# The mixture's last three blocks of rows: scattered by DMA, or added to the tokens by TensorE with 0/1 matrices

### Which function is being tuned?

```python
h   = rmsnorm(x, ln2_w)
s   = sigmoid(h @ Wr)                                # 896 x 32
top = the 8 largest of (s + expert_bias) per token
w   = s at those 8, divided by their sum
y   = sum over the 8 of w * ((silu(h @ Wg[e]) * (h @ Wu[e])) @ Wd[e])
y  += (silu(h @ Wsg) * (h @ Wsu)) @ Wsd              # one shared expert
x   = x + y
```

### Which lines change?

The last three blocks (69 to 71) are not scattered. ScalarE writes a high part of their result (type fp32r, from PSUM), VectorE the rest as a low part. VectorE builds, during blocks 7 to 13, a 0/1 matrix for each of the three blocks and each of the seven tiles of tokens (row p, column t is 1 where row p of the block belongs to token t). After the shared expert's last tile TensorE multiplies them: for each tile of tokens three blocks times two parts, 42 matmuls in all, into a bank for each tile; for the last two tiles this goes on top of the shared expert's product in its bank. VectorE adds a bank to x. `TAIL` falls from 10 to 7, so that four blocks (65 to 68) go to the even sums alone. Both even sums are now loaded by SyncE. The high and low parts take the space of the ring's sixth place: all loads now go to place r % 5, and for a rank without tokens `ends`, the number of blocks that a load five ranks later waits for, is now 72, where it was 0.

```diff
-TAIL = 10
+LAST = 3
+NSC = NBLK - LAST
+TAIL = 7
...
-        ring = sb("ring", [P, (RING + 1) * EW])
+        ring = sb("ring", [P, RING * EW])
+        y_hi = sb("y_hi", [P, LAST, D], F32R)
+        y_lo = sb("y_lo", [P, LAST, D], F32R)
...
+        def load_even(sp):
+            for i in range(2):
+                sp.wait_ge(summed[i], 16 * pairs_in(0, NBLK))
             for h in range(LOADS):
                 to = min(2 * h + 2, NT)
-                e.dma_start(into[:, 2 * h:to, :],
...
+                sp.wait_ge(odd_done, to)
+                for i, into, arrived in ((0, y, early_in[h]), (1, x2, late_in[h])):
+                    sp.dma_start(into[:, 2 * h:to, :],
...
             for r in range(E_MOE):
                 if r >= RING:
                     last = sp.value_load(ends[0:1, r - RING:r - RING + 1], min_val=0, max_val=NBLK)
                 expert = sp.value_load(order[0:1, r:r + 1], min_val=0, max_val=E_MOE - 1)
-                at = sp.value_load(slots_at[0:1, r:r + 1], min_val=0, max_val=RING * EW)
                 if r:
                     sp.wait_ge(ring_in, 16 * r)
                 if r >= RING:
                     sp.wait_ge(dn_done, last + FRONT)
-                sp.dma_start(ring[:, bass.ds(at, EW)], w_dram[bass.ds(expert, 1)].squeeze(0)).then_inc(ring_in, 16)
+                sp.dma_start(ring[:, r % RING * EW:(r % RING + 1) * EW], w_dram[bass.ds(expert, 1)].squeeze(0)).then_inc(ring_in, 16)
             sp.wait_ge(ring_in, 16 * E_MOE)
-            sp.wait_ge(odd_done, NT)
-            load_even(sp, 0, y, early_in)
+            load_even(sp)
...
-                if n:
+                if 1 <= n <= NSC:
                     scatter(n - 1)
-            scatter(NBLK - 1)
...
+            def last_high(n):
+                act.wait_ge(dn_done, FRONT + n + 1)
+                act.activation(y_hi[:, n - NSC, :], ps_d[(FRONT + n) % 2][:, :], ACT.Copy).then_inc(y_hi_done, 1)
...
-                dve.tensor_scalar(to_slot[:, :], ps_used[0:1, :], float(EW), None, ALU.mult).then_inc(tab_step, 1)
+                dve.tensor_scalar(never[:, :], ps_ends[0:1, :], 0.5, 2.0 * NBLK, ALU.is_lt, ALU.mult).then_inc(tab_step, 1)
...
-                dve.tensor_scalar(ends[:, :], ps_ends[0:1, :], 0.5, 0.25, ALU.mult, ALU.add).then_inc(tabs_done, 1)
...
+                dve.tensor_tensor(ended_row[:, :], ps_ends[0:1, :], never[:, :], ALU.add).then_inc(tab_step, 1)
...
+                dve.tensor_scalar(ends[:, :], ended_row[:, :], 0.5, 0.25, ALU.mult, ALU.add).then_inc(tabs_done, 1)
...
+            def last_low(n):
+                dve.wait_ge(y_hi_done, n - NSC + 1)
+                dve.tensor_tensor(y_lo[:, n - NSC, :], ps_d[(FRONT + n) % 2][:, :], y_hi[:, n - NSC, :].bitcast(F32),
+                                  ALU.subtract).then_inc(yb_done, 1)
+
+            def one_hot(l, k):
+                dve.tensor_scalar(hot(l, k), last_count[:, :], last_at[:, l, k:k + 1], None, ALU.is_equal
+                                  ).then_inc(hot_done, 1)
...
             def add_last(b):
-                dve.wait_ge(late_in[b // 2], 16)
-                dve.wait_ge(first_sum, b + 1)
-                dve.tensor_tensor(x[:, b, :], x[:, b, :], x2[:, b, :], ALU.add).then_inc(total_sum, 1)
+                dve.wait_ge(hot_mm, b + 1)
                 dve.wait_ge(total_sum, b + 1)
+                dve.tensor_tensor(x[:, b, :], last_bank[b][:, :], x[:, b, :], ALU.add).then_inc(add_done, 1)
+                dve.wait_ge(add_done, FRONT + b + 1)
                 dve.bn_stats(g.stats[:, b, :], x[:, b, :])
...
+            def last_blocks(k):
+                for l in range(LAST):
+                    for part in (y_hi, y_lo):
+                        o = pe.matmul(last_bank[k][:, :], hot(l, k), part[:, l, :],
+                                      start=(l == 0 and part is y_hi and k < FRONT),
+                                      stop=(l == LAST - 1 and part is y_lo))
+                o.then_inc(hot_mm, 1)
```

More of the change, by code:

```diff
@@ L70 @@
 for _name, _w in (("count", max(P, NHC)), ("before", P), ("steps", 2 * E_MOE), ("halves", T // HP), ("token", NT), ("spare", 1),
-                  ("id", 2), ("own", E_MOE)):
+                  ("id", 2)):
     MCONSTS[_name] = (_at, _w)
@@ L1930, in moe @@
         y = sb("y", [P, NT, D])
+        hT_at = (nc.sbuf_base + 31) // 32 * 32
         hT = sb("hT", [P, KC, T])
         shared = sb("shared", [P, EW])
-        ring = sb("ring", [P, (RING + 1) * EW])
+        ring = sb("ring", [P, RING * EW])
+        y_hi = sb("y_hi", [P, LAST, D], F32R)
+        y_lo = sb("y_lo", [P, LAST, D], F32R)
         mv = sb("mv", [P, NT, 2])
@@ L1961, in moe @@
         ends = sb("ends", [1, E_MOE], I32)
-        to_slot = sb("to_slot", [1, E_MOE])
-        slots_at = sb("slots_at", [1, E_MOE], I32)
+        never = sb("never", [1, E_MOE])
+        ended_row = sb("ended_row", [1, E_MOE])
         upper_at = (nc.sbuf_base + 31) // 32 * 32
@@ L1977, in moe, with hot @@
         aT = sb("aT", [P, 2, NC, P])
+        last_count = sb("last_count", [P, P])
+        last_idx = sb("last_idx", [P, LAST])
+        last_at = sb("last_at", [P, LAST, NT])
+        hot_front = nc.alloc_sbuf_tensor_at(f"{name}_hot_front", [P, KC, T], F32R, offset=hT_at)
+        hot_back = sb("hot_back", [P, LAST, (NT - FRONT) * P], F32R)
+        def hot(l, k):
+            if k < FRONT:
+                return hot_front[:, l, tile(k)]
+            return hot_back[:, l, tile(k - FRONT)]
         ps_n, ps_r = g.bank[0:4], g.bank[4:6]
@@ L1981, in moe, with unit_bank @@
         ps_c, ps_l = g.bank[5], g.bank[7]
+        def unit_bank(b):
+            return 3 + (NBLK + b) % 2
         ps_pos = ps_c[:, 0:NT * E_MOE].rearrange("p (b e) -> p b e", b=NT)
@@ L1990, in moe @@
         ps_ends = g.bank[6][0:2, 192:192 + E_MOE]
-        ps_used = g.bank[6][0:2, 224:224 + E_MOE]
+        last_bank = [g.bank[i] for i in (7, 5, 6, 0, 1, unit_bank(FRONT), unit_bank(FRONT + 1))]
         halves = (slice(0, HP), slice(HP, P))
@@ L2013, in moe @@
         (bt_done, bT_done, yb_done, upper_done) = map(sem, ("bt", "bT", "yb", "upper"))
+        (count_in, y_hi_done, hot_done, hot_mm) = map(sem, ("count_in", "y_hi", "hot", "hot_mm"))
         (tab_step, rank_mm, tab_mm, tabs_done, ob_done, row_done, first_sum, total_sum) = map(sem, (
@@ L2025, in pairs_in @@
         def pairs_in(at, n):
-            return sum(sums_of(m) == at for m in range(n))
-        def load_even(e, i, into, arrived):
-            e.wait_ge(summed[i], 16 * pairs_in(0, NBLK))
+            return sum(sums_of(m) == at for m in range(min(n, NSC)))
+        def load_even(sp):
+            for i in range(2):
+                sp.wait_ge(summed[i], 16 * pairs_in(0, NBLK))
             for h in range(LOADS):
                 to = min(2 * h + 2, NT)
-                e.dma_start(into[:, 2 * h:to, :],
-                            sums_dram[i][2 * h * P:to * P, :].rearrange("(b s) d -> s b d", s=P)
-                            ).then_inc(arrived[h], 16)
+                sp.wait_ge(odd_done, to)
+                for i, into, arrived in ((0, y, early_in[h]), (1, x2, late_in[h])):
+                    sp.dma_start(into[:, 2 * h:to, :],
+                                 sums_dram[i][2 * h * P:to * P, :].rearrange("(b s) d -> s b d", s=P)).then_inc(arrived, 16)
         def unit_of(b):
@@ L2049, in _ @@
             sp.dma_start(shared[:, :], w_dram[E_MOE]).then_inc(shared_in, 16)
+            sp.dma_start(last_count[:, :], consts_dram[:, MCONSTS["count"][0]:MCONSTS["count"][0] + P]).then_inc(count_in, 16)
             sp.wait_ge(zero_set, 1)
@@ L2059, in _ @@
             sp.dma_start(rows_dram[0:T, D:HR].rearrange("(b s) e -> s b e", b=NT), score[:, :, :]).then_inc(share_set, 16)
-            sp.wait_ge(tabs_done, 4)
+            sp.wait_ge(tabs_done, 3)
             for r in range(E_MOE):
@@ L2107, in _ @@
                 gather(n)
+            pool.wait_ge(idx_done, 5)
             for n in range(NBLK):
@@ L2184, in load_odd @@
                     act.dma_start(into[:, :, :], sums_dram[i][0:T, :].rearrange("(b s) d -> s b d", b=NT)).then_inc(odd_in, 16)
+            def last_high(n):
+                act.wait_ge(dn_done, FRONT + n + 1)
+                act.activation(y_hi[:, n - NSC, :], ps_d[(FRONT + n) % 2][:, :], ACT.Copy).then_inc(y_hi_done, 1)
             collect_a(3)
-            act.wait_ge(tabs_done, 4)
+            act.wait_ge(tabs_done, 3)
             act.wait_ge(list_done, NT)
@@ L2202, in _ @@
                 silu_of(FRONT + n)
+                if n - 1 >= NSC:
+                    last_high(n - 1)
                 if 1 <= n < NBLK - 1:
@@ L2208, in _ @@
                     load_odd()
+            last_high(NBLK - 1)
             silu_of(unit_of(FRONT))
+            silu_of(unit_of(FRONT + 1))
             collect_a(unit_of(FRONT))
-            silu_of(unit_of(FRONT + 1))
-            act.wait_ge(odd_done, NT)
-            load_even(act, 1, x2, late_in)
             collect_a(unit_of(FRONT + 1))
```

(65 more changed lines are left out.)

### What did one profiled run look like?

One profiled execution on the slowest core, in us unless ns is written; L12 is line 12 of the kernel. 1 busy time (PEld: TensorE's weight loads), 2 busy tenths in 40 slices (PEclk: granted clock), 3 DMA queues, 4 the chain that ended last, 5 costly groups with the idle time before them and its releaser, 6 DMA issues. The chain is left out here.

```text
span 2320.2 us, 40623 instructions
## 1 busy us (share of the span) xinstructions
PE 2142.7 (92%) x14955; PEld 1557.8 (67%) x14955; DVE 1318.1 (57%) x2409; ACT 928.0 (40%) x1673; POOL 990.8 (43%) x858
## 2 busy tenths in 40 slices
PE   7989999788999998889999999588989999989998
PEld 7668877577888887543333333277767777769997
DVE  4754677738787878443333333587853666653333
ACT  2432232345454544246666665125542333232220
POOL 2524555546655664226666665265532110012220
PEclk9999999899999999999999999799999999999999
DMA  3011000221111210567666879530021001011110
GB/s 130 34 60 53 34 28 11 69 68 60 55 61 54 64 50 19 201 220 178 137 144 157 239 197 297 170 97 15 2 78 45 28 28 42 1 34 49 54 54 32
DMA packets 56928, 194.41 MB, mean 84 GB/s; under 512 B 8244, under 2 KB 8500, under 8 KB 49844
## 3 DMA queue, kind: packets, MB, share of 16 engines
q1 hardware_dynamic: 36676, 147.45, 18.4%
q0 software_dynamic: 17280, 38.94, 8.7%
q10 hardware_dynamic: 2784, 5.51, 0.7%
HBM read 158.71 MB, written 33.16 MB: 83 GB/s over the span
## 5 line engine op out<-in xcount | busy, mean ns | idle before, releaser
L2445 PE MATMUL bank<-m_ring,m_bT 128*64 x576 | 262.6, 598 | 0.8 <-DMA m_ring<-in_m_w 0.7
L2447 PE MATMUL bank<-m_upper,m_bT 128*64 128x512 f32 x576 | 262.6, 598 | 0.0
L2368 DVE SCALAR_TENSOR_TENSOR m_prod<-bank,m_slot_rows,m_silu 64x256 f32<-64x256 f32 x144 | 69.6, 483 | 264.5 <-ACT m_silu L2119 261.9
L2445 PEld LDWEIGHTS bank<-m_ring,m_bT 128*64 128x64 f32 x576 | 72.9, 136 | 136.3 <-issue 136.3
L2091 POOL DMA_INDIRECT m_sum<-m_yb,m_idx x72 | 102.8, 1428 | 140.4 <-DVE m_yb L2379 111.1
L1083 ACT ACTIVATE y_att_p_rows<-bank,y_att_n_top 112x375 f32<-112x375 f32 x128 | 71.7, 573 | 183.0 <-DVE y_att_n_top L1129 183.0
L2171 ACT ACTIVATE m_upper<-m_ring 128x1024 f32 x144 | 143.5, 1047 | 3.2 <-issue 3.1
L2473 PE MATMUL bank<-m_ring,m_aT 128*64 x288 | 136.7, 597 | 1.2 <-DVE m_aT L2385 1.2
L2475 PE MATMUL bank<-m_upper,m_aT 128*64 128x512 f32 x288 | 136.7, 597 | 0.0
L333 PE MATMUL bank<-f_lead_hi,f_w_hi 128*128 128x448 f32 x288 | 111.4, 387 | 13.8 <-POOL f_w_lo L1601 4.3
L2656 POOL TENSOR_TENSOR z_w_lo<-z_raw,z_w_hi 128x1024 fp32r<-128x1024 f32 x21 | 50.4, 2398 | 154.7 <-ACT z_w_hi L2682 154.7
(11 more groups left out here) (488 smaller groups left out, 6194.1 us busy)
## 6 DMA issues: line engine op xcount, KB each, us to landing
m_ring<-in_m_w SPq DMA_DIRECT2D x32, 1536.0 KB, 7.9
f_lead_raw<-in_f_wq SPq DMA_DIRECT2D x64, 256.0 KB, 2.6
z_raw<-in_z_w SPq DMA_DIRECT2D x7, 1536.0 KB, 6.6
f_att_wo_raw<-in_f_wo SPq DMA_DIRECT2D x16, 512.0 KB, 4.3
m_sum<-m_slot_rows SPq DMA_DIRECT2D x4, 2048.0 KB, 17.8
x_c_raw<-in_ctxT SPq DMA_DIRECT2D x8, 752.0 KB, 10.4
y_c_raw<-in_ctxT SPq DMA_DIRECT2D x8, 752.0 KB, 10.0
a_raw<-in_a_wqk SPq DMA_DIRECT2D x8, 256.0 KB, 2.8
```

What stands on the lines that cost most here:

```text
L2445: pe.matmul(ps_gu[u % 2][0:HP, :], bT[:, n % 2, k, 0:HP], ring[:, bass.ds(slot + at, D)], start=(k == 0), stop=(k == KC - 1))
L2447: o = pe.matmul(ps_gu[u % 2][HP:P, :], bT[:, n % 2, k, HP:P], upper[:, n % 2, at:at + D], start=(k == 0), stop=(k == KC - 1))
```

### How long did it take before?

| what | value |
|---|---|
| time, median of 3 runs | 2320.65 us (2314.97 to 2322.76) |
| the profiled execution: span of its one core | 2320.2 us |
| TensorE matmul busy | 2142.7 us (92%) |
| VectorE busy | 1318.1 us (57%) |
| GpSimd busy | 990.8 us (43%) |
| ScalarE busy | 928.0 us (40%) |
| mean granted TensorE clock | 0.973 |
| loads `m_ring<-in_m_w` | 32 of 1536 KB, 7.9 us to landing |
| scatters `m_sum<-m_yb` | 144, on GpSimd 1428 and 1410 ns each |

### What did the forecast say?

TensorE was taken to pace the mixture's blocks at 6.10 us until about block 62. The stage's end, 1467 + 40 + 21.5 = 1528.5 against 1502.5, gave 26 us slower: 2345 us forecast, range 2328 to 2356.

### What happened to the run time?

Run time went up by 1.4%.

The kernel after took 2354.5 us (median of four runs, 2351.0 to 2361.5) against 2321.7 us before: 33 us more, ratio 1.0136 with a 95% interval of 1.011 to 1.0162. It is slower by 1.4%.

A forecast was written before the change was run, and what follows sets the result against it.

The forecast's parts named there:

- Late loads, read from the tail of before: In the mixture's tail: the last ring loads serve experts without tokens, and the change puts 4 to 7 behind block 71.
- How many: likeliest six, 40 us: Loads behind block 71, ahead of the even loads: 4 to 7, one after another, 6.7 us each; likeliest six, 40 us.
- Block 71 near 67 us behind block 60, because the old pace comes back: Blocks 60 to 71: 67.2 us at the 6.10 us pace instead of 74.7, so block 71 ends near 1467 us.
- 21.5 us from the first load of the sums to the end: End of the stage: 20.0 us before from first even load to end, 21.5 with the added step from PSUM.
- The 42 matmuls hide: TensorE's added matmuls in the tail finish under the late loads; no time of their own was added.
- The sum: End of stage: 1467 + 40 + 21.5 = 1528.5 us, against 1502.5 before, so 26 us slower.
- The other way that was named, about 2308 us if no load comes late: Rival: at least 27 experts have tokens, stage ends near 1490, about 2308 us; no own chance, faster overall 0.09.

### Why was the prediction right, and which of its terms were off?

The main cause: the change gives up the ring's sixth place and makes the loads that stood there wait for the last block. Seven loads of 1536 KB that no block with tokens needs then run one after another, 47.6 us (1468.1 to 1515.7 us), in SyncE's queue ahead of the loads of the sums that the stage ends with. The kernel before with that waiting alone took 2349.9 us, the kernel after without those loads 2307.1 us, against 2321.7 before and 2354.5 after.

- *Late loads, read from the tail of before.* The forecast said that the last loads of before serve nobody and that the change puts some of them behind block 71. Held. Before, the last loads followed each other at 7.6 to 9.7 us (8 to 9 in the forecast), unpaced by the blocks, while TensorE did not wait for them; that is how loads for nobody look in this profile.
- *How many: likeliest six, 40 us.* This is the term that was mis-sized. It was seven, 47.6 us, 6.8 us each (6.7 forecast). Seven was the far end of the 4 to 7 that it named. The rank whose end released a load at block 60 was the last one with tokens: 20 experts, the low end of the 20 to 23 that the forecast named. The count of half blocks fitted 20 best (112 full ones and about half a one lost per expert is 122, and that rank ended at half block 121 or 122), and the forecast leaned to the middle instead.
- *Block 71 near 67 us behind block 60, because the old pace comes back.* The pace came back; block 71's result was taken 65.1 us behind block 60's, where it had been 74.7, and sooner than forecast since the last block has no gate and up product of a next block behind it (3.8 us from block 70's result to block 71's). The slow pace had begun at block 65, not at about 62 as the forecast had it. It put the old delay down to crowded DMA engines together with even-only blocks that wait for one another. With the seven loads alone left out of the kernel before, and the ten even-only blocks kept, 7.6 of the 9.6 us came back; with these loads behind block 71, 8.7. So the delay needed the loads, and the shorter even-only phase and the blocks that are not scattered have the other 1 to 2 us at most.
- *21.5 us from the first load of the sums to the end.* It was 23.3: fourteen adds that begin 3.7 us after the first load and take 10.4 us (1519.4 to 1529.8 us), then seven pairs of add and statistics of 1.33 us.
- *The 42 matmuls hide.* Held. They ran from 1479.9 to 1490.1 us and ended 26 us before the sums could be loaded. With the late loads left out they run beside VectorE's adds (1480.1 to 1490.3 us), and the adds from PSUM, from 1485.8 us on, wait for none of them.
- *The sum.* 26 us slower was forecast for the stage, 32.5 came. Three errors make these 6.5 us: 7.6 us too little for the loads, 1.8 us too little behind them, and, the other way, 2.9 us too little gain ahead of them (the first late load went out 64.6 us behind block 60, not 67.5). That they partly cancel is luck. The time forecast, 2345 us, was 9.5 below the 2354.5 measured; it was itself 1.7 us lower than the sum, 26 us on the 2320.65 of before, gives.
- *The other way that was named, about 2308 us if no load comes late.* Its condition, at least 27 experts with tokens, was not met, since 12 experts have none. Its price is near what the kernel took with the late loads left out, 2307.1 us, though no run has such a routing.

What the scattering was replaced for is worth little here: with these inputs the three blocks hold no token, so by the code TensorE adds zeros, where the scatters had added to rows of no token. With the unused loads left out on both sides, the kernel that scatters all blocks took 2310.5 us (ratio to before 0.9926 to 0.9969) and the one that adds the last three by TensorE 2307.1 us (0.9896 to 0.9941). The intervals overlap, and in the traces the ends of the stage are 1.2 us apart (92.6 and 91.4 us from block 60). Whether that is a gain is left open, and so is what it would be with the loads still beside the blocks.

### What carries over to other kernels?

When a change takes a buffer away, list who used it and for whom: here it was the parking place of work that nobody needs, and without it that work moved from beside the path onto it. SyncE issued its loads in the order of its program: the sums were loaded from 1515.7 us on, behind loads that had to wait for the end, and from 1463.1 us on where those loads were left out. So look for transfers that no engine waits for, and for what is queued behind them. Before removing a wait from a slow tail, ask what else runs there: the scatters were slowed by a neighbour's traffic, and with these inputs the traffic could simply be left out. And ask which of the work has rows at all: here the last 11 of 72 blocks, 65.1 us, have none.

### What did the runs show of the hardware?

Scatters land later beside large loads. Between 1436 and 1464 us the adding scatters of the kernel before, with the ring's loads beside them, took 7.5 us to land in the median (6.6 to 8.2, in the four of eight that its trace times; until about 1448 us the reading back of the odd sums ran beside them too). With those loads moved behind block 71 and every scatter kept, the ten scatters there took 3.6 us (3.4 to 4.4). The reading back of the odd sums does the same: in that second kernel the two scatters issued as it began, at 1420.0 and 1421.7 us, took 7.8 and 7.9 us. The Trainium skill, "DMA: Bandwidth & Descriptors", section "Queues, rings and completion order", says that each DMA engine takes turns between its queues, a packet at a time; the trace agrees so far as scatters beside loads from another queue take twice as long (7.5 us against 3.6) and are not stopped.

A load that waits for the one before it to land does not fill the DMA engines even when it is alone: seven in 47.6 us, with a DMA share of 0.65 and 230 GB/s between 1468 and 1516 us, while the crowded tail of before moved 334 GB/s at 0.98 between 1415 and 1445 us.
